# Another order of TensorE's work inside a step of the second attention

## The edit

TensorE's step was: scores of pair 0, turn 0, scores of pair 1, turn 1, unit 0, unit 1, turn 2, unit 2, the value products, turn 3, the other units. It becomes: the value products, the scores of both pairs, then turn 0, unit 0, turn 1, unit 1, turn 2, unit 2, turn 3, the other units. ScalarE's list becomes: for each head an exponential, the copy of the unit before, the copy of the turned matrix. VectorE copies the value products out at the head of the step, ahead of the maxima. The value products wait for the maxima of the step before, and the second pair's scores for this step's value products to be copied out.

```diff
-            def score(i, p, sched, first_one, lag):
+            def score(i, p, sched, first_one):
...
-                        pe.wait_ge(out_ready.sem, out_ready.at(i, p - LAG_VALUE))
+                        pe.wait_ge(out_ready.sem, out_ready.at(i, p - LAG_VALUE + 1))
...
-                    if lag:
-                        turn(*lag, g)
...
-                pe.wait_ge(maxed.sem, maxed.at(i, min(4 * p + 4, HEADS)))
+                pe.wait_ge(maxed.sem, maxed.at(i, min(4 * p, HEADS)))
...
+                    if behind:
+                        value(*behind, sched, first_one, i, p)
                     if p < STEPS:
-                        score(i, p, sched, first_one, lag)
+                        score(i, p, sched, first_one)
                     units = units_of(sched, p)
                     for m in range(4):
-                        if behind and m == 3:
-                            value(*behind, sched, first_one, i, p)
-                        if lag and (m > 1 or p >= STEPS):
+                        if lag:
                             turn(*lag, m)
                         for u, unit in units[m:m + 1] if m < 3 else units[m:]:
                             project(u, unit, sched, i)
...
                     for m in range(4):
-                        if lag and m < 2:
-                            keep_turned(*lag, m)
                         if p < STEPS:
                             exp(i, 4 * p + m)
-                        if lag and m == 3:
-                            keep_turned(*lag, 2)
                         if m:
                             for args in units[m - 1:m]:
                                 take(*args, sched, i)
-                    if lag:
-                        keep_turned(*lag, 3)
+                        if lag:
+                            keep_turned(*lag, m)
...
+                    behind = lagging(p, LAG_VALUE, i)
+                    if behind:
+                        keep_group(*behind)
                     if p < STEPS:
                         for m in range(4):
                             find_max(i, g + m)
...
-                    behind = lagging(p, LAG_VALUE, i)
                     for m in range(4):
-                        if behind and m == 3:
-                            keep_group(*behind)
```

## The program it belongs to

```python
def _L1_xattn_ref(q, k, v, attention_mask, w_qs, w_ks, w_vs, W_o, b_o, gamma, beta):
    scale = jnp.asarray(np.sqrt(d), q.dtype)
    Q = jnp.einsum('bqd,hdk->hbqk', q, w_qs)
    K = jnp.einsum('bsd,hdk->hbsk', k, w_ks)
    V = jnp.einsum('bsd,hdv->hbsv', v, w_vs)
    scores = jnp.einsum('hbqk,hbsk->hbqs', Q, K) / scale
    scores = jnp.where(attention_mask[None, :, :, :], -jnp.inf, scores)
    attn = jax.nn.softmax(scores, axis=-1)
    out = jnp.einsum('hbqs,hbsv->hbqv', attn, V)
    cat = out.transpose(1, 2, 0, 3).reshape(b, qlen, h * vd)
    lin = cat @ W_o.T + b_o
    z = lin + q
    ...
x = x + jnp.tanh(g_xattn[0]) * _L0_xattn_ref(_layernorm(x, axis=-1), ctx_1024, ...)
x = x + jnp.tanh(g_ffn[0]) * _L0_ffn_ref(_layernorm(x, axis=-1), ...)
x = x + jnp.tanh(g_xattn[1]) * _L1_xattn_ref(_layernorm(x, axis=-1), ctx_1024, ctx_1024, ...)
x = x + jnp.tanh(g_ffn[1]) * _L1_ffn_ref(_layernorm(x, axis=-1), ...)
```

## Where the time went without the edit

| | |
|---|---|
| time, median of 3 runs | 1465.75 us (1461.24 to 1466.14) |
| span of the profiled execution | 1489.2 us |
| TensorE matmul busy | 1299.5 us, 87% of the span |
| TensorE weight load busy | 1012.5 us, 68% |
| VectorE busy | 865.2 us, 58% |
| ScalarE busy | 821.1 us, 55% |
| second attention, 650 to 1267 us | TensorE matmul 602.97 of 617.00 us, VectorE 426.81, ScalarE 354.61 |

### One profiled run, no edit

How to read it: one execution, slowest core, us unless ns; L and a number is a source line. 1 busy time by engine, 2 the same in 40 slices (tenths; PEclk the granted TensorE clock), 3 DMA queues, 4 the chain that set the end, 5 groups by cost and what they waited for, 6 DMA issues and landing times. The chain is left out here.

```text
span 1489.2 us, 35357 instructions
## 1 busy us (share of the span) xinstructions
PE 1299.5 (87%) x10336; PEld 1012.5 (68%) x10336; DVE 865.2 (58%) x2869; ACT 821.1 (55%) x2242; POOL 448.6 (30%) x825
## 2 busy tenths in 40 slices
PE   5898889888449999979999999999999999459991
PEld 3666666666338888868777787878787877336661
DVE  4766566566335645687666767667666767322223
ACT  3887677777335655576555645565555655223332
POOL 6425554454312342530012121121312121322221
PEclk9999999999769999999999999999999999769996
DMA  7943133230043542410000000000000014312215
GB/s 223 365 133 112 54 112 101 68 112 12 12 136 131 198 141 105 122 37 24 12 13 23 11 12 11 14 20 12 23 11 23 0 40 171 125 39 62 64 61 146
DMA packets 45829, 115.03 MB, mean 77 GB/s; under 512 B 9048, under 2 KB 29208, under 8 KB 42044
## 3 DMA queue, kind: packets, MB, share of 16 engines
q1 hardware_dynamic: 38080, 97.26, 20.0%
q0 software_dynamic: 7168, 14.99, 3.1%
q10 hardware_dynamic: 480, 1.64, 0.4%
HBM read 70.42 MB, written 47.65 MB: 79 GB/s over the span
## 5 line engine op out<-in xcount | busy, mean ns | idle before, releaser
L844 ACT COPY b_prob_t<-b_ps_t 128x300 f32<-128x300 f32 x256 | 103.8, 406 | 150.7 <-PE b_ps_t L728 149.0
L836 ACT ACTIVATE b_prob<-b_prob,b_low 100x361 f32<-100x361 f32 x256 | 153.4, 600 | 20.0 <-DVE b_low L984 19.5
L1592 ACT ACTIVATE a_prob<-a_prob,a_low 100x361 f32<-100x361 f32 x256 | 153.3, 601 | 0.2 <-DVE a_low L1735 0.2
L660 PE MATMUL b_ps_p<-b_context_part,b_wk_part 128*128 128x362 f32 x768 | 150.1, 338 | 0.4 <-DVE b_keys_lo L915 0.4
L666 PE MATMUL b_ps_p<-b_wv_part,b_context_part 128*128 128x512 f32 (+1 forms) x576 | 149.7, 404 | 0.0
L1600 ACT COPY a_prob_t<-a_ps_t 128x300 f32<-128x300 f32 x256 | 97.5, 407 | 91.9 <-PE a_ps_t L1494 77.5
L984 DVE CUSTOM_DVE_ANT_0 b_prob<-b_ps_s,b_mask_bias 100x361 f32<-100x361 f32 x256 | 124.7, 531 | 38.3 <-PE b_ps_s L716 18.4
L1735 DVE CUSTOM_DVE_ANT_0 a_prob<-a_ps_s,a_mask_bias 100x361 f32<-100x361 f32 x256 | 121.4, 531 | 33.1 <-PE a_ps_s L1484 24.1
L728 PE MATMUL b_ps_t<-ident,b_prob 100*128 100x100 f32 x768 | 118.5, 263 | 12.8 <-ACT b_prob_t L844 9.7
L660 PEld LDWEIGHTS b_ps_p<-b_context_part,b_wk_part 128*128 128x128 f32 x768 | 125.3, 189 | 1.3 <-DVE b_keys_lo L915 0.7
L728 PEld LDWEIGHTS b_ps_t<-ident,b_prob 100*128 100x128 f32 x768 | 78.2, 142 | 59.4 <-issue 40.1
(11 more groups left out here) (307 smaller groups left out, 2641.9 us busy)
## 6 DMA issues: line engine op xcount, KB each, us to landing
rows_in<-zero SPq DMA_DIRECT2D x44, 514.0 KB, 6.1
w<-in_c_fc SPq DMA_DIRECT2D x8, 1024.0 KB, 7.0
w<-in_c_proj SPq DMA_DIRECT2D x8, 1024.0 KB, 5.7
a_context<-in_ctx SPq DMA_DIRECT2D x16, 361.0 KB, 3.6
b_context<-in_ctx SPq DMA_DIRECT2D x16, 361.0 KB
rows_in<-rows_in SPq DMA_DIRECT2D x8, 514.0 KB, 5.4
f_xe<-rows_in SPq DMA_DIRECT2D x8, 514.0 KB
f_xe<-rows_in SPq DMA_DIRECT2D x32, 128.5 KB
```

The costliest lines, as they stand in the source:

```text
L660: ins = nc.tensor.matmul(bank[:, 0:LN2], w_parts["k"][a][:, k, t * P:(t + 1) * P], cx_parts[s][b][:, k, :], start=m == 0, stop=m == DK * l ...
L836: nc.scalar.activation(prob[0:S, k, 0:L], prob[0:S, k, 0:L], ACT.Exp, bias=low[0:S, k:k + 1], scale=-1.0, accum_out=total[0:S, k:k + 1]).t ...
L1592: nc.scalar.activation(prob[0:S, k, 0:L], prob[0:S, k, 0:L], ACT.Exp, bias=low[0:S, k:k + 1], scale=-1.0, accum_out=total[0:S, h:h + 1]).t ...
```

## On the chip

Run time went up by 0.97%.

The changed kernel takes 1477.47 us, median of 4 (1475.62 to 1478.15), against 1463.49 us for the kernel before in the same comparison. The ratio is 1.0097 with a 95% interval of 1.0077 to 1.0116: slower by 14.0 us.

What follows compares the result with a forecast made beforehand. TensorE was taken to bound the second attention. About 3 us gained and 6 us lost an iteration left net 3 us times 8, some 24 us slower: 1489 us, range 1450 to 1520.

Steps and rivals of the forecast that it cites:

- TensorE bounds the second attention: Second attention: TensorE's matmuls are busy 602.97 of 617.00 us; the sum of its work stays, block order changes.
- 0.25 us a step for fewer switches: TensorE's step: with score pairs adjacent and value products beside them, an estimated 0.25 us less per step.
- 1.0 us for a norm no longer waited for: One step of each iteration: turns come later, which ends the wait for the norm, 1.02 us.
- ScalarE's list alone, 6 us an iteration: Alternating turns wait for ScalarE's copies: 0.5 to 1 us in most steps, about 6 us an iteration.
- 2.95 was reckoned: ScalarE's chain of exponentials and copies starts late, about 2.95 us into the step, as scores follow the value products.
- The 0.73 us for an exponential: ScalarE's list: exponential 0.73 us from start to start, key copy 0.36, turned copy 0.3 to 0.4, about 1.4 a turn.
- the one wait that was named: TensorE's turns: each needs the turn before copied by ScalarE, behind an exponential and a unit's copy; about 1.4 us a turn.
- Steps with two or three units: Steps with few units: two turns are adjacent and the next value products wait for the last copy, 2 us of waits.
- The sum, 3 us an iteration and 24 us in all: Second attention: net loss of 3 us an iteration, times 8, some 24 us slower.
- The strongest way to the other side: ScalarE, busy 354.61 of 617 us, keeps up; TensorE runs dense; saved switches and norm waits give 1445 us; chance faster 0.23.

## Review

### Why the prediction was right in direction and wrong in its terms

The cause of the measured outcome, 14.0 us slower (1477.5 against 1463.5 us, ratio 1.0097, 1.0077 to 1.0116): the new order makes TensorE's work denser, but ties its blocks so closely to the copies of ScalarE and VectorE that it waits for more than it saves. TensorE's starts of weight loads, parted into work (the shortest time from one block to the next in any trace) and waits (the rest), show it: an iteration of the second attention had 76.4 us of work and 4.2 us of waits before, and has 70.7 and 11.2 us after (76.1 and 4.5, 71.5 and 10.4 where the least time between two adjacent turns counts as work). That is 1.3 us more; over the seven full iterations it is 9 us, and the last iteration, with few units to fill gaps, takes 3.4 us more (57.9 against 54.5 us). Some 1.4 us of these are TensorE's clock, by the one trace: behind three turns that start 1.04 us apart the granted clock is 0.50, the level of 1.2 GHz, for 3.3 us, where it stays 1.00 before. Together 12 us, against 12.3 us in the two traces from first to last scores and 14.0 us in the measured times.

The costly part is the value products at the head of the step. Moved there alone, with the rest of the kernel as before, they cost 29.6 us (1492.5 us). The rest of the change alone, adjacent scores and alternating turns with the value products in their old place, costs 9.6 us (1472.5 us). Both together cost 14, so the parts do not add up: with the value products at the head, the adjacent scores and the alternation give 15 us back.

Which wait carries the loss can't be named, and the runs show why. By the block that starts late, the waits grew by 3.2 us ahead of scores (the second pair waits for VectorE's copy of the value products), 2.2 us ahead of turns (for ScalarE's copy of the turn before; 1.0 us by the other count) and 1.1 us ahead of a Q unit (its bank is still held). With the wait ahead of scores taken out of two steps, by putting VectorE's work on the output projection later, it fell from 0.9 to 0.2 us in each and the time was 3 us more (1480.7 us): the units then waited for their banks. The same move in the kernel before cost 9 us, so the waits that went may have been worth some 6 us. With the copy of the value products on ScalarE the time was 3 us less (1474.6 us). With ScalarE's copy of a turned matrix ahead of the unit's copy it did not change (1478.3 us). With that copy ahead of the exponential the waits ahead of turns fell from 4.3 to 3.4 us an iteration and the time rose by 26 us (1503.6 us), since VectorE then waited for late exponentials. That last run is the clearest: this reordering of ScalarE's list does not buy off the wait for turns, as each engine's fixed list passes a delay on to the next. The loss is shown as a sum of such waits, not as one of them. No run gave the turns a second bank, or the value products banks of their own, which would end a wait without moving anything in a list; whether the saved work could be kept that way, or by any set of lists, stays open.

Point by point:

- TensorE bounds the second attention, and the sum of its operations stays. Right: the counts of matmuls are equal, and what changed is how blocks follow each other.
- The gain was put at 0.25 us a step for fewer switches. The net is seen in steps 1 and 2, 0.22 us each (8.91 to 8.69 and 9.51 to 9.29 us). As work alone the term was mis-sized: 4.7 to 5.7 us an iteration by the two counts, 0.6 to 0.7 us a step. A good part is that the value products no longer follow a unit in the middle of a step: from a V unit to scores or value products the loader takes 1.6 us from start to start, from a V unit to a turn 1.25 to 1.4. Turn and scores differ in their tile shape, and the loader idles 0.25 us from one to the other; two adjacent pairs of scores start 0.42 us apart, without idle time, where the value products are back behind the units. The Trainium skill's page "TensorEngine Tiling (Array Packing)", under Key Properties, says that a change of tiling mode drains TensorE; the trace agrees with it there, with 0.25 us.
- The gain also had 1.0 us for a norm no longer waited for. That step failed. The row put the wait down to VectorE's norm, but the norm that this turn reads had ended at 962.55 us; ScalarE's copy of the turn before ran up to 974.56 us, and the turn's load began at 974.68. The changed kernel has the same wait in the same step, 0.93 us, for the same copy. Step 0 fell by 0.2 us only.
- The loss was put down to ScalarE's list alone, 6 us an iteration. The mechanism is in the trace: the first exponential of a step starts 2.77 us behind its value products (median), where 2.95 was reckoned, and ScalarE's idle time for maxima rose from 11 to 101 us in 405. The size was off. The 0.73 us for an exponential held some idle time: in the changed kernel it is 0.59 us from start to start, and the chain of exponential, key copy and turned copy is 1.24 us, not 1.4, against 1.17 us that a turn with a key unit takes TensorE. Waits ahead of turns grew by 1.0 to 2.2 us by the two counts, against 6; the loss reached 5.9 to 7.0 us, most of it through two waits that the prediction did not name, the scores waiting for VectorE and the Q unit for its bank. The diff showed the first: the new wait on the copy of the value products stood in it, and VectorE has 1.8 us of work on the output projection just ahead of that copy in steps 3 and 7.
- Steps with two or three units were to lose 2 us, since two turns are adjacent there. In a full iteration only step 0, with two units, has them so. It lost nothing, as it had had 1.4 us of waits before. The last iteration has such steps too, and takes 3.4 us more.
- The sum, 3 us an iteration and 24 us in all, was too high by 10 us: the gain was larger than reckoned, the loss about as large or a little larger, and their difference, 1.3 us with 3.4 us in the last iteration, smaller. The direction and the range of 1450 to 1520 us held, the direction by luck in part: the growth of the one wait that was named, 1.0 to 2.2 us, is less than the 4.7 to 5.7 us of work saved, and the two unnamed waits, 4.3 us, turn the balance.
- The strongest way to the other side, TensorE running dense because ScalarE is busy only 57% of the time, was put at 1445 us, where the stated gain of 3 us in 8 iterations gives 1442. It did not happen, and the runs show that the share of busy time says little here: ScalarE is idle for a quarter of the time ahead of exponentials, and late for the copies behind them.

### What to carry to other kernels

Where three engines work through fixed lists at one pace, reckon a change of order as work saved and waits made, and look through the diff for every new wait: which instructions stand ahead of the awaited one in the list of its engine. Work that is brought together at the head of a step leaves the other engines idle there and late afterwards. A wait taken away counts for nothing before the time falls: alterations of the changed kernel that took one away as forecast gave between 5 us less and 26 us more.

### What was not expected of the hardware

The profile can put the wait of one turn down to two engines: the row of the weight load named VectorE's norm and the row of the matmul ScalarE's copy (0.93 and 0.77 us at the same turn). Neither the size nor the name in the row told which was right: the norm that this turn reads had ended at 939.89 us, and ScalarE's copy of the turn before at 951.32, 0.12 us ahead of the load at 951.44. Only the rows of the other engines, with their start and duration, showed it.

The granted clock of TensorE can fall inside a stage that it bounds. In the last iteration of the changed kernel its matmuls were busy for 2.06 of 3.70 us while turns waited for copies, and then the granted clock was 0.50 for 3.3 us; in the kernel before, whose last iteration is 3.4 us shorter, it stayed 1.00. The order of these events is all that the traces show.

The Trainium skill's page "TensorE: Matmul & The Clock Gate", in "Architectural detail", says that ScalarE's and VectorE's queues are strictly first in, first out, and that only TensorE's weight loads can be pulled ahead. The runs fit that: in the kernel with the value products put back, the copy of turn 0, loaded at 1014.81 us, began at 1016.84 us, behind an exponential that had waited 5.37 us for its maximum.
